# A second feed-forward product as one Strassen level in 39 of 64 chunks

## What was changed

In chunks 1 to 14 of passes 1 and 3 and chunks 4 to 14 of pass 2 (39 chunks) the second product is done as one level of Strassen's scheme: `h` (1024 x 1024) and `W2` (1024 x 1024) are cut into 2 x 2 blocks, seven block products of 4 x 4 matmuls replace eight, 28 groups of four matmuls in place of 16 groups of eight. Each of the seven products has an accumulator of its own (four take the room of `y`, three are in the new `Mx`), converted at the entry of a pass (`enter_products`, two additions) and combined once, ahead of chunk 15. VectorE forms the sums of blocks of `h` (one of 2048 columns and twelve of 512 during the first product, four of 512 in steps 8 to 11 of the second). The sums of blocks of `W2` are formed by VectorE in pass 0, stored to device memory in bf16 and loaded block by block by SyncE from pass 1 on, in place of GpSimd's loads. In these chunks the exponent tiles are added by GpSimd and VectorE in turn, ScalarE makes the high half of the sum and GpSimd the low half, and the attention work stands after every third group rather than every second. To make room, keys and values go to device memory once and return one head pair at a time.

The core of the diff; the tables of loads and the waits of stores are left out:

```diff
+FIRST = [None, 1, 4, 1]
+
+
+def in_products(gc):
+    p, c = gc // NCHK, gc % NCHK
+    return p > 0 and FIRST[p] <= c < NCHK - 1
+
+
+NST = [28 if in_products(g) else 16 for g in range(NGC)]
+YB = [sum(NST[:g]) for g in range(NGC + 1)]
+HB = [17 * sum(in_products(k) for k in range(g)) for g in range(NGC + 1)]
+ORDER = [3, 4, 6, 2, 7, 5, 1]
...
+def visit_steps(gc):
+    if in_products(gc):
+        return {1 + 3 * v: v for v in range(8)}
+    return {2 * v: v for v in range(8)}
+
+
+def den_step(gc):
+    return 22 if in_products(gc) else 10
...
+        E1, E2 = ow[:, 0:4, :], ow[:, 4:8, :]
+        WB = [W2[:, s // 2, 4 * (s % 2):4 * (s % 2) + 4, :] for s in range(4)]
+        MS = {1: Mx[:, 0], 4: Mx[:, 1], 5: Mx[:, 2], 7: y[:, 0, 0:4, :], 2: y[:, 0, 4:8, :],
+              3: y[:, 1, 0:4, :], 6: y[:, 1, 4:8, :]}
...
+            def block_loads(p, done):
+                for g, m, s in WHEN[p].get(done, []):
+                    e.wait_ge(s_l2, done)
+                    e.dma_start(out=WB[s], in_=d_wc[g % NCHK, m].rearrange("p (a b) -> p a b", b=512)
+                                ).then_inc(s_wc[s], 16)
...
+            def add_second(bt):
+                n, kc = bt // 4, 2 * (bt % 4)
+                e.wait_ge(s_ex, 2 * bt + 2)
+                if kc == 0:
+                    if n > 0:
+                        e.wait_ge(s_sum, 9 * n)
+                    e.tensor_tensor(out=acc[:, :], in0=XS[0], in1=XS[1], op=ALU.add).then_inc(s_sum, 1)
+                else:
+                    e.wait_ge(s_sum, 9 * n + kc)
+                    e.tensor_tensor(out=acc[:, :], in0=acc[:, :], in1=XS[(kc + 1) % 4],
+                                    op=ALU.add).then_inc(s_sum, 1)
+
+            def low_part(n):
+                e.wait_ge(s_sum, 9 * n + 8)
+                e.tensor_tensor(out=hl[:, 1, :], in0=acc[:, :], in1=hl[:, 0, :],
+                                op=ALU.subtract).then_inc(s_sum, 1)
...
+                    if prod:
+                        pos, t = i // 4, i % 4
+                        m = ORDER[pos]
+                        if t == 0:
+                            e.wait_ge(s_wc[NEED[gc, pos][0]], 16 * NEED[gc, pos][1])
+                            if pos == 0:
+                                e.wait_ge(s_h, 16 * gc + 7)
+                            elif pos == 1:
+                                e.wait_ge(s_h, 16 * gc + 16)
+                            elif pos == 2:
+                                e.wait_ge(s_hs, HB[gc] + 1)
+                            elif pos < 6:
+                                e.wait_ge(s_hs, HB[gc] + 13)
+                            else:
+                                e.wait_ge(s_hs, HB[gc] + 17)
+                        ring_free(r)
+                        t0 = t * 128
+                        for u in range(4):
+                            if m in (3, 1):
+                                lhs = h[:, u, t0:t0 + 128]
+                            elif m == 4:
+                                lhs = h[:, 4 + u, 512 + t0:640 + t0]
+                            elif m == 6:
+                                lhs = E1[:, u, t0:t0 + 128]
+                            elif m == 2:
+                                lhs = h[:, u, 512 + t0:640 + t0]
+                            elif m == 7:
+                                lhs = E2[:, u, t0:t0 + 128]
+                            else:
+                                lhs = h[:, 4 + u, t0:t0 + 128]
+                            mm = e.matmul(B[r % 2], lhs, WB[NEED[gc, pos][0]][:, u, :],
+                                          start=(u == 0), stop=(u == 3))
+                        mm.then_inc(s_l2, 1)
...
+                def high_part(n):
+                    e.wait_ge(s_sum, 9 * n + 7)
+                    if n > 0:
+                        e.wait_ge(s_ao, n)
+                    e.activation(out=hl[:, 0, :], in_=acc[:, :], func=AF.Identity).then_inc(s_sum, 1)
...
+            def weight_sums(c):
+                for dh in range(2):
+                    e.wait_ge(s_w2[dh], 32 * (c + 1))
+                if c > 1:
+                    e.wait_ge(s_wst, 16 * 5 * (c - 1))
+                b11, b21, b12, b22 = WB
+                for i, (x0, x1, op) in enumerate([(b12, b22, ALU.subtract), (b21, b11, ALU.subtract),
+                                                  (b11, b12, ALU.add), (b21, b22, ALU.add),
+                                                  (b11, b22, ALU.add)]):
+                    e.tensor_tensor(out=STG[i].rearrange("p (a b) -> p a b", b=512),
+                                    in0=x0, in1=x1, op=op).then_inc(s_cw, 1)
...
+            def hidden_sums(gc):
+                p = gc // NCHK
+                e.wait_ge(s_h, 16 * gc + 8)
+                e.wait_ge(s_l2, YB[gc])
+                e.wait_ge(s_o, 16 * p)
+                e.wait_ge(s_kv, 32 * (p // 2 + 1))
+                e.tensor_tensor(out=E1, in0=h[:, 0:4, 512:1024], in1=h[:, 0:4, 0:512],
+                                op=ALU.subtract).then_inc(s_hs, 1)
+                for r in range(4):
+                    a11, a12 = h[:, r, 0:512], h[:, 4 + r, 0:512]
+                    a21, a22 = h[:, r, 512:1024], h[:, 4 + r, 512:1024]
+                    e.wait_ge(s_h, 16 * gc + 10 + 2 * r)
+                    e.tensor_tensor(out=E2[:, r, :], in0=a12, in1=a22, op=ALU.subtract).then_inc(s_hs, 1)
+                    e.wait_ge(s_hs, HB[gc] + 1)
+                    e.tensor_tensor(out=a21, in0=a21, in1=a22, op=ALU.add).then_inc(s_hs, 1)
+                    e.wait_ge(s_hs, HB[gc] + 3 * r + 2)
+                    e.tensor_tensor(out=a12, in0=a11, in1=a12, op=ALU.add).then_inc(s_hs, 1)
+
+            def first_sum(gc, r):
+                e.wait_ge(s_l2, YB[gc] + 4)
+                e.wait_ge(s_hs, HB[gc] + 13)
+                e.tensor_tensor(out=h[:, r, 0:512], in0=h[:, r, 0:512], in1=h[:, 4 + r, 512:1024],
+                                op=ALU.add).then_inc(s_hs, 1)
...
+            def combine(gc):
+                p = gc // NCHK
+                e.wait_ge(s_y, YB[gc])
+                for i, (m, o, op) in enumerate([(7, 1, ALU.add), (6, 1, ALU.add), (7, 4, ALU.add),
+                                                (6, 2, ALU.subtract), (7, 5, ALU.subtract),
+                                                (6, 3, ALU.add), (2, 4, ALU.add), (3, 5, ALU.add)]):
+                    if i > 1:
+                        e.wait_ge(s_cm, 8 * (p - 1) + i)
+                    e.tensor_tensor(out=fl(m), in0=fl(m), in1=fl(o), op=op).then_inc(s_cm, 1)
+
+            def add_first(bt):
+                n, kc = bt // 4, 2 * (bt % 4)
+                if kc:
+                    e.wait_ge(s_ex, 2 * bt + 1)
+                    e.wait_ge(s_sum, 9 * n + kc - 1)
+                    e.tensor_tensor(out=acc[:, :], in0=acc[:, :], in1=XS[kc % 4],
+                                    op=ALU.add).then_inc(s_sum, 1)
...
+                prod = in_products(gc)
+                if prod:
+                    if c == FIRST[p]:
+                        enter_products(gc)
+                    hidden_sums(gc)
+                if p > 0 and c == NCHK - 1:
+                    combine(gc)
...
+                    if prod:
+                        m, t = ORDER[i // 4], i % 4
+                        if c == FIRST[p]:
+                            e.wait_ge(s_y, YB[gc])
+                            e.wait_ge(s_tf, 2 * p)
+                            if p == 1:
+                                e.wait_ge(s_wst, 16 * 5 * (NCHK - 2))
+                            else:
+                                e.wait_ge(s_cm, 8 * (p - 1))
                         else:
-                            e.wait_ge(s_fb, 16 * p)
-                        e.tensor_tensor(out=y[:, dh, t, :], in0=B[RG[gc, i] % 2], in1=b2bc[:, dh, :],
-                                        op=ALU.add).then_inc(s_y, 1)
+                            e.wait_ge(s_y, YB[gc - 1] + i + 1)
+                        if c == FIRST[p] and m in (1, 4, 5):
+                            e.tensor_copy(out=MS[m][:, t, :], in_=pb).then_inc(s_y, 1)
+                        else:
+                            e.tensor_tensor(out=MS[m][:, t, :], in0=pb, in1=MS[m][:, t, :],
+                                            op=ALU.add).then_inc(s_y, 1)
+                        if nj and steps.get(i - 3) is not None and steps[i - 3] < 4 * nj:
+                            add_first(4 * JB[gc] + steps[i - 3])
+                        if 8 <= i < 12:
+                            first_sum(gc, i - 8)
```

More of the change, by code:

```diff
@@ L58, with block_tables @@
 UTS = [(u, ts) for u in range(8) for ts in range(2)]
+FIRST = [None, 1, 4, 1]
[6 more added lines that the diff above has]
+ORDER = [3, 4, 6, 2, 7, 5, 1]
+def block_tables():
+    need, seq, cnt = {}, {}, [0, 0, 0, 0]
+    for p in range(1, NPASS):
+        run = [(p * NCHK + c, m) for c in range(FIRST[p], NCHK - 1) for m in range(7)]
+        freed = [YB[run[0][0]]] * 4
+        at = {}
+        for q, (g, m) in enumerate(run):
+            s = q % 4
```

(134 more changed lines are left out.)

191 lines of the change are left out of this document (132 added, 59 removed).

## The computation

```python
xn = layernorm(x)
# attention: 16 heads of 64; k and v from a stride-2 depthwise convolution (1024 keys)
out = softmax(q @ k.T / 8) @ v @ out_w.T + out_b
# feed-forward: all 8 experts for every token, hidden width 2048
norm_g = g / (g + 1e-6)                         # g: top-1 gate, temperature 0.5
h = gelu(einsum('nd,edh->neh', xn, w1) + b1)
y = einsum('neh,ehd->ned', h, w2) + b2
ffn = (y * norm_g[:, None, None]).sum(axis=1)
result = x + out * silu(ffn)
```

## The kernel as it stood

| | |
|---|---|
| time, median of 3 runs | 4317.77 us (4315.46 to 4861.53) |
| profiled execution, own time | 4312.63 us |
| its span | 4310.9 us (cores 4297.5 to 4310.9) |
| granted TensorE clock, mean | 0.997 to 0.999 |
| TensorE matmuls busy | 4249.4 us (99%), 20754 instructions |
| VectorE busy | 1659.8 us (39%), 2200 instructions |
| ScalarE busy | 1605.0 us (37%) |
| GpSimd busy | 455.7 us (11%) |
| DMA | 352.71 MB, mean 82 GB/s |

### One profiled run, no edit

The page is one execution under the profiler, slowest core; times in us unless marked ns, Lnnn a source line. Parts: engine busy times, 40 slices in busy tenths (PEclk is TensorE's granted clock), DMA queues, the critical chain, the costliest instruction groups (busy, mean ns, idle before and its releaser), DMA issues.

```text
span 4310.9 us, 60037 instructions; the slowest of 8 cores (4297.5 to 4310.9 us)
## 1 busy us (share of the span) xinstructions
PE 4249.4 (99%) x20754; PEld 1831.9 (42%) x20754; DVE 1659.8 (39%) x2200; ACT 1605.0 (37%) x2152; POOL 455.7 (11%) x868
## 2 busy tenths in 40 slices
PE   7999999999999999999999999999999999999998
PEld 3444444444444444444444444344444444444443
DVE  4243543332434423323443344533425323323334
ACT  2324444333244433333322244443333433333332
POOL 2111011011010111011011101011010110011010
PEclk9999999999999999999999999999999999999999
DMA  9544434445554344344484434344355444344443
GB/s 173 93 82 68 68 58 74 65 65 88 127 96 91 57 81 69 64 71 72 93 159 98 83 62 69 57 71 74 63 88 131 68 78 69 65 72 76 67 70 97
DMA packets 146478, 352.71 MB, mean 82 GB/s; under 512 B 17416, under 2 KB 17544, under 8 KB 144656
## 3 DMA queue, kind: packets, MB, share of 16 engines
q0 software_dynamic: 121856, 297.92, 42.5%
q1 hardware_dynamic: 23472, 50.87, 3.8%
q10 hardware_dynamic: 864, 0.09, 0.0%
HBM read 629.90 MB, written 16.78 MB: 150 GB/s over the span
## 4 chain that ended last, share of the span: by engine, by line
PE 94%; DVE 2%; issue 2%; DMA 2%; DVEq 0%; POOL 0%; SPq 0%; ACT 0%; POOLq 0%; ACTq 0%
PE pA L484 40%; PE pB L601 40%; PE pA L528 3%; PE pV L562 3%; PE pS L544 2%; DMA ows<-ow 1%; PE pS L454 1%; PE pV L454 1%; PE pA L544 1%; PE pS L424 1%; PE pS L430 1%; PE pV L424 1%; PE pV L430 1%; PE pV L583 1%; DVE acc L903 0%
## 5 line engine op out<-in xcount | busy, mean ns | idle before, releaser
L601 PE MATMUL pB<-W,h 128*128 128x512 bf16 x8192 | 1856.0, 379 | 7.7 <-DVE y L953 4.1
L484 PE MATMUL pA<-xn,W 128*128 128x512 bf16 x8192 | 1799.2, 380 | 2.9 <-ACT xn L663 2.9
L957 DVE TENSOR_TENSOR y<-pB,y 128x512 f32<-128x512 f32 x960 | 660.7, 688 | 2219.6 <-PE pB L601 2214.5
L697 ACT ACTIVATE h<-pA,b1s 128x512 bf16<-128x512 f32 x1024 | 703.4, 687 | 1466.2 <-PE pA L484 1466.2
L601 PEld LDWEIGHTS pB<-W,h 128*128 128x128 bf16 x8192 | 769.0, 98 | 1042.6 <-issue 176.7
L484 PEld LDWEIGHTS pA<-xn,W 128*128 128x128 bf16 x8192 | 782.2, 98 | 945.3 <-issue 18.1
L295 POOL DMA_DIRECT2D W<-w x512 | 270.9, 529 | 1562.8 <-PE pA L484 1518.8
L301 POOL DMA_DIRECT2D W<-w x256 | 135.3, 533 | 2082.9 <-PE pB L601 2082.5
L903 DVE TENSOR_TENSOR acc<-acc,og 128x1024 f32<-128x1024 f32 x256 | 312.3, 1220 | 14.4 <-DVE acc L903 1.4
L742 ACT ACTIVATE X<-pS 128x1024 bf16<-128x1024 f32 x128 | 130.7, 1021 | 291.4 <-PE pS L546 238.9
L742 ACT ACTIVATE og<-pS 128x1024 bf16<-128x1024 f32 x128 | 130.7, 1021 | 236.0 <-PE pS L546 219.3
(11 more groups left out here) (128 smaller groups left out, 1944.7 us busy)
## 6 DMA issues: line engine op xcount, KB each, us to landing
W<-w POOLq DMA_DIRECT2D x512, 256.0 KB, 3.9
W<-w POOLq DMA_DIRECT2D x256, 512.0 KB, 7.0
xt<-x SPq DMA_DIRECT2D x64, 256.0 KB, 4.0
out<-og SPq DMA_DIRECT2D x64, 256.0 KB, 3.0
xt<-x SPq DMA_DIRECT2D x24, 512.0 KB, 4.4
qws<-qw POOLq DMA_DIRECT2D x32, 256.0 KB, 4.5
ows<-ow POOLq DMA_DIRECT2D x7, 1024.0 KB, 10.8
y<-x SPq DMA_DIRECT2D x8, 512.0 KB, 12.0
```

Source lines behind the costliest of these rows:

```text
L484: mm = e.matmul(A[i % 2], W1[:, u, cc, :], xn[half][:, cc, ts * 512:(ts + 1) * 512], start=(cc == 0), stop=(cc == 7))
L601: mm = e.matmul(B[r % 2], h[:, u, t * 128:(t + 1) * 128], W2[:, dh, u, :], start=(u == 0), stop=(u == 7))
L697: e.activation(out=h[:, u, ts * 512:(ts + 1) * 512], in_=A[i % 2], func=AF.Gelu, bias=b1[:, uh * 8 + u, e_i:e_i + 1]).then_inc(s_h, 1)
L957: e.tensor_tensor(out=y[:, dh, t, :], in0=B[RG[gc, i] % 2], in1=y[:, dh, t, :], op=ALU.add).then_inc(s_y, 1)
```

## Forecast, written ahead of the run

TensorE was taken to bound the kernel, with 94% of the chain that ended last. The terms -135 + 109 + 58 + 20 summed to +52 us, giving 4370 us, range 4295 to 4450.

## Measured

Change in run time: +3.2%.

The changed kernel takes 1.0319 times as long as the kernel before (95% interval 1.0225 to 1.0412), about 140 us more: slower, where 4370 us (4295 to 4450) had been predicted. Its profiled execution took 4452.63 us (before: 4312.63 us).

What follows compares the result with a forecast made beforehand.

Steps and rivals of the forecast that it cites:

- the matmuls: Second product of 39 chunks: 112 matmuls in place of 128, 0.216 us each, takes 135 us off the path.
- the bank limit: Groups of four in 39 chunks: two PSUM banks allow 1.01 us a group, TensorE needs 0.86; 2.8 us per chunk, 109 us.
- VectorE's sums in the middle of the stage: Steps 8 to 11: four sums of at most about 0.69 us beside one exponent sum; 1.5 us lost per chunk, 58 us.
- a late VectorE and waits for GpSimd: VectorE late from hidden sums or waiting for GpSimd's exponent share, whose length no row prices: 0.5 us per chunk, 20 us.
- pass 0 and the traffic: Weight sums of pass 0 fall into first products, where VectorE is idle, and cost nothing; the traffic costs nothing either.
- The way to the other side: Second product: four sums at half the assumed length, exponent sums hidden behind attention work, only the bank limit left; about 4292 us.

## Afterwards

### Why the prediction was wrong

The main cause of the measured slowdown: in the 39 chunks with the new scheme (product chunks) TensorE saves 135 us of matmuls and then waits for PSUM banks for longer than that, 152.7 us in the trace, because VectorE empties them too late. With those chunks alone put back to 16 groups of eight the kernel took 4350.18 us, against 4452.63 with them. With every matmul in place, but VectorE's accumulations at half width and GpSimd's additions and VectorE's sums inside the second product at an eighth or less, it took 4255.43 us, and 15.9 us of these waits were left.

The prediction came to +52 us: -135 for the matmuls, +109 for the bank limit, +58 for VectorE's sums in the middle of the stage, +20 for a late VectorE and waits for GpSimd, and nothing for pass 0 and the traffic. The profiled execution became 140 us longer. Two terms failed.

- **The first step that failed: 20 us, 0.5 per chunk, for a late VectorE and for GpSimd, whose length "no row prices".** GpSimd's additions take 2.13 us against VectorE's 1.22; with them narrowed to 64 of 1024 columns the kernel took 4363.36 us, 89 us less. Some 47 of these come from the seven chunks with two attention jobs (from 6.5 us longer to 0.25 us shorter each), 39 from the 30 with one. In a two-job chunk VectorE, whose queue is in order, waits up to 3.6 us for GpSimd's first sum of the second job, which stands behind the low part of the first, and the evictions wait with it. The lower clock level that followed these waits is part of this: 27 us of it in six of the seven chunks, worth up to 14 us by estimate (half the time at half the rate), and none with the additions narrowed. The Trainium skill, "GPSIMD Engine Reference", section "3.1 Elementwise — side-by-side cycle accounting", gives 1.96 times VectorE's time for a float32 addition of 2048 columns. Here 1024 columns show 1.74 (2.12 against 1.22 us).
- **The other step that failed: "the weight sums of pass 0 ... fall into first products ... and cost nothing; so does the traffic".** Chunks 3 to 15 of pass 0, which form weight sums too, kept their length within 0.4 us each, so the sums cost nothing; the queue did. The stores of weight blocks, keys and values delay key stores and input tiles behind them, 29 us in pass 0 and 10 in pass 2. With the product chunks put back alone 35 us remain; with two input tiles loaded ahead of the stores 23 us are gone.
- **One price for all 39 chunks.** The sum allowed each 4.8 us less the 3.5 saved, 1.3 us. The 30 with one job measured 1.5. The seven with two jobs measured 6.5 each, 36 us more than allowed, and the two without a job 6.5 each, 10 us more; in those the layer norm stands between VectorE's evictions, which no term held. With the 39 us of passes 0 and 2, 6 in the one-job chunks and -2 elsewhere this is the 89 us by which the sum fell short of the +141 us in chunk lengths.
- **The bank limit was right in kind and about right in size.** The prediction said that filling a bank, starting the addition, adding and handing back take 2.02 us, so that two groups of four need that where TensorE alone needs 1.73. Measured: 2.04 us. With the accumulations at half width (0.42 us each) the kernel fell by 119 us, where the stall was put at 109; part of the 119 is relief in the middle of the stage.
- **The middle of the stage came out right by luck.** It was put at 1.5 us per chunk from four sums of 0.69 us. They take 0.42 us where nothing disturbs them, but 0.93 on average, because they stand still while GpSimd adds: one that began under a GpSimd addition took 1.75 us in place of 0.41, while an eviction that reads PSUM kept its 0.68. The Trainium skill, page "SBUF — State Buffer", section "SBUF: two separate sides", calls the port pair of VectorE and GpSimd an exclusive lock, held for a whole instruction, also against VectorE instructions with two SBUF inputs while GpSimd reads SBUF. The trace agrees: the sum has both inputs in SBUF and ended 0.30 us after GpSimd. A sum priced too long and a wait left out cancelled in the one-job chunks; with GpSimd narrowed these came to 0.25 us longer than before the change.
- **The way to the other side**, 4292 us with only the bank limit left, did not occur: the four sums did run at little more than half the assumed length when alone, but GpSimd's additions and the queue of stores took more than that gave.
- **That GpSimd shares the exponent sums** is no mistake of the change: with all of them on VectorE the kernel took about 4553 us, 100 us more.

What stays open: how the last 40 us between the fastest cut kernel, 4255 us, and the ideal 4215 (4350 less 135) divide among the layer norm in the two chunks without a job, the lower clock and the short groups themselves was not tried. Neither was another order for the stores of keys, behind which some 12 us of pass 0 remain.

### What to carry to other kernels

Fewer matmuls in shorter groups are only worth having if a bank's round trip (filling, the start of the eviction, the eviction, the way back), divided by the number of banks, is no longer than the filling; here 0.86 + 0.34 + 0.69 + 0.13 us over two banks is 1.01 against 0.86, and that alone ate most of a 12.5% cut. Only two banks were tried. Work moved to another engine came back here as a wait for three reasons: the receiving engine was slower, it held up the first engine's instructions on SBUF, and it stood in a queue ahead of something that the first engine waits for in order. Price each kind of stage by itself, and not an average one. Stores added to a queue were cheap in bandwidth and dear in order: look at what stands behind them.

### What the runs showed of the hardware that was not expected

- A VectorE addition of 512 bf16 columns with both inputs in SBUF took 0.42 us, against 0.69 for the float32 form; 2048 columns took 1.23 us.
- The waits of some 3 us on TensorE cost more than themselves. In one two-job chunk (pass 2, chunk 5) TensorE stood idle for 3.12 us, and the clock was at 1.2 GHz after it: four matmuls took 1.87 us in place of 1.02, and the mean clock was 0.69 over 11 us. The trace shows the lower of the two clock levels for 24 us in all of the kernel before and for 79 us in the changed one; six of its stretches lie in two-job chunks (pass 1, chunks 3 and 4; pass 2, chunks 5 to 8). With GpSimd's additions narrowed none of these six is left.
